# A deformable convolution with a mixture of experts behind it: GpSimd's transfers spaced evenly, experts' numbers loaded a block ahead, the end in another order, a block's rows turned ahead of the step's convolution

## The edit

- GpSimd: in an iteration of 36 gathers of patches, the eight gathers of a join (`collect`) stand at samples 1 to 17 and not 21 to 35, the eight scatters (`spread`) at 19 to 35 and not at 13 to 20 in a row, the four fills of a chunk's ends at 20 to 33 and not 21 to 24. A chunk's blocks may begin six steps later for it.
- Experts' numbers: TensorE loads those of a block when the block begins, in front of the result's product of the block before; the run-time check of their bounds is left out, on TensorE and on ScalarE.
- The end: a block that begins once the convolutions are over ("late") begins at every third step, and its stages stand four steps apart (turned at 0, first product at 4, second at 8, summed at 9, stored at 10, loaded at -5); before, it began at each step, with 0, 0, 1, 4, 5 and -2. The joins' iterations follow from the new plan. By `plan()` 52 blocks are late before and 56 with the change; the last block begins at step 772 before and 885 with it; the last groups are joined at iterations 43 to 48 before, 46, 47, 50 and 51 with it.
- TensorE: in a step `take_block` stands in front of the convolution of the pair before, and not behind it.

```diff
--- before.py
+++ after.py
@@ -58,6 +58,13 @@
 ZW = C + 16
 ZRING, WRING, HRING, YRING = 5, 2, 2, 3
 LOADS = 4
+CLAMPED = "list_blocks counts experts from 0 and takes the minimum with E - 1"
+
+
+
+COLLECT_AT = (1, 3, 5, 8, 10, 12, 14, 17)
+SPREAD_AT = (19, 21, 23, 26, 28, 30, 32, 35)
+FILL_AT = (20, 25, 29, 33)
 
 
 def constant_columns():
@@ -84,20 +91,29 @@
     begins, joins, step = [], [], -1
     last_b = FIRST[-1] + LAG_B
     for c, n in enumerate(CHUNKS):
-        ready = (FIRST[c] + n - 1 + LAG_R) * PAIRS + 12
+        ready = (FIRST[c] + n - 1 + LAG_R + 1) * PAIRS
         for _ in range(BLOCKS[c]):
             step = max(step + 1, ready)
-            while step // PAIRS < last_b and step % 3 == 2:
+            while step % 3 == 2 if step // PAIRS < last_b else step % 3:
                 step += 1
             begins.append(step)
-        done = (step + PAIRS - 1) // PAIRS
+        done = (step + (9 if step // PAIRS < last_b else 0) + PAIRS - 1) // PAIRS
         for _ in range(n):
             joins.append(max(done, joins[-1] + 1 if joins else 0))
     return begins, joins
 
 
 BEGINS, JOINS = plan()
-FETCH, RESULT, SUMMED, STORED = -2, 1, 4, 5
+
+
+
+FETCH, BEGUN, HIDDEN, RESULT, SUMMED, STORED = (-2, -5), (0, 0), (0, 4), (1, 8), (4, 9), (5, 10)
+OPENING, WEIGHTS_NEXT = (-2, -1), (0, 1)
+NUMBERED = (0, 6)
+
+
+def is_late(b):
+    return BEGINS[b] >= (FIRST[-1] + LAG_B) * PAIRS
 
 
 def build(nc, groups, xg, conv_w, conv_b, off_w, off_b, router_w, w1, b1, w2, b2,
@@ -347,7 +363,7 @@
         N_CONST = len(CONSTS) + CC * 3 + TILES
         N_PAD = 4 * TABLES
 
-        last = max(JOINS[-1] + 1, (BEGINS[-1] + STORED) // PAIRS) + 1
+        last = max(JOINS[-1] + 1, (BEGINS[-1] + STORED[1]) // PAIRS) + 1
 
         def active(i):
             on = {s: 0 <= i - lag < groups
@@ -370,7 +386,11 @@
 
         def block_at(i, j, phase):
 
-            return begins_at.get(i * PAIRS + j - phase)
+            return next(iter(blocks_at(i, j, phase)), None)
+
+        def blocks_at(i, j, phase):
+            found = [begins_at.get(i * PAIRS + j - phase[late]) for late in range(2)]
+            return [b for late, b in enumerate(found) if b is not None and is_late(b) == late]
 
         def chunk_of_block(b):
             return max(c for c in range(len(CHUNKS)) if BLOCK0[c] <= b)
@@ -386,7 +406,7 @@
 
         def block_bank(b):
 
-            return ps_t[1] if b % 2 and BEGINS[b] >= (groups + LAG_B) * PAIRS else ps_f
+            return ps_t[1] if b % 2 and is_late(b) else ps_f
 
         def before_in_bank(b):
 
@@ -479,7 +499,7 @@
                         bring_in(a)
                     if (b := block_at(i, j, STORED)) is not None:
                         store_block(b)
-                    if (b := block_at(i, j, FETCH)) is not None:
+                    for b in blocks_at(i, j, FETCH):
                         fetch_block(b)
                     if j == 10 and on["A"]:
                         keep_table(a)
@@ -581,16 +601,16 @@
                     nc.gpsimd.indirect_dma_start(
                         patch[:, n % GRING], None, table,
                         bass.IndirectOffsetOnAxis(idx_ring[:, g % RING, s:s + 1], 0)).then_inc(s_patch[n % GRING], 16)
-                    if 13 <= s < 13 + SLOTS and on["R"]:
-                        spread(s - 13)
-                    if s == 17 and on["M"]:
+                    if s in COLLECT_AT and on["O"]:
+                        collect(COLLECT_AT.index(s))
+                    if s == 16 and on["M"]:
                         rsqrt_tiles()
-                    if s == 19 and on["A"]:
+                    if s == 20 and on["A"]:
                         rsqrt_channels(a)
-                    if 21 <= s < 21 + ZROWS // ZDMAS and chunk_over:
-                        fill_ends(s - 21)
-                    if 21 <= s < 21 + 2 * SLOTS and s % 2 and on["O"]:
-                        collect((s - 21) // 2)
+                    if s in SPREAD_AT and on["R"]:
+                        spread(SPREAD_AT.index(s))
+                    if s in FILL_AT and chunk_over:
+                        fill_ends(FILL_AT.index(s))
 
             for a in range(LAG_B):
                 rsqrt_channels(a)
@@ -684,7 +704,8 @@
                         till = min(b + LOADS, BLOCK0[c + 1])
                         act.wait_ge(s_blk, c + 1)
                         _, got = nc.values_load_multi_w_load_instructions(
-                            block_e[0:1, b:till], engines=[mybir.EngineType.Activation], min_val=0, max_val=E - 1)
+                            block_e[0:1, b:till], engines=[mybir.EngineType.Activation], min_val=0, max_val=E - 1,
+                            skip_runtime_bounds_check_because=CLAMPED)
                         experts.update(zip(range(b, till), got))
                     return experts[b]
 
@@ -694,6 +715,10 @@
                         act.wait_ge(s_weights, 16 * len(WEIGHTS))
                     act.wait_ge(s_h, count(b - WRING + 1))
                     nc.scalar.copy(w1e[:, b % WRING].unsqueeze(1), w1s[:, bass.ds(e, 1)]).then_inc(s_w1e, 1)
+
+                def next_weights(b):
+                    if b + 1 < NBLOCKS and chunk_of_block(b + 1) == chunk_of_block(b):
+                        first_weights(b + 1)
 
                 def take_block(b):
                     act.wait_ge(s_zin_t, b + 1)
@@ -723,14 +748,17 @@
                         nc.scalar.activation(th[:], red[:, 3], ACT.Tanh, scale=0.5).then_inc(s_th, 1)
                     if j == 9 and on["P"]:
                         squash_mask(p)
-                    if (b := block_at(i, j, 0)) is not None:
+                    if (b := block_at(i, j, BEGUN)) is not None:
                         if b == 0:
                             first_weights(b)
                         take_block(b)
-                        if b + 1 < NBLOCKS and chunk_of_block(b + 1) == chunk_of_block(b):
-                            first_weights(b + 1)
+                        if not is_late(b):
+                            next_weights(b)
+                    if (b := block_at(i, j, HIDDEN)) is not None:
                         hidden_block(b)
-                    if (b := block_at(i, j, FETCH)) is not None and b and b in BLOCK0:
+                    if (b := block_at(i, j, WEIGHTS_NEXT)) is not None and is_late(b):
+                        next_weights(b)
+                    if (b := block_at(i, j, OPENING)) is not None and b and b in BLOCK0:
                         first_weights(b)
                     if j in (0, 1) and on["A"]:
                         take_channels(a, j)
@@ -1220,7 +1248,8 @@
                         till = min(b + LOADS, BLOCK0[c + 1])
                         pe.wait_ge(s_blk, c + 1)
                         _, got = nc.values_load_multi_w_load_instructions(
-                            block_e[0:1, b:till], engines=[mybir.EngineType.PE], min_val=0, max_val=E - 1)
+                            block_e[0:1, b:till], engines=[mybir.EngineType.PE], min_val=0, max_val=E - 1,
+                            skip_runtime_bounds_check_because=CLAMPED)
                         experts.update(zip(range(b, till), got))
                     return experts[b]
 
@@ -1239,13 +1268,15 @@
                 for j in range(PAIRS):
                     if on["B"]:
                         transpose_pair(j)
-                        if j:
-                            convolve_pair(j - 1)
-                    if (b := block_at(i, j, 0)) is not None:
+                    if (b := block_at(i, j, BEGUN)) is not None:
                         take_block(b)
+                    if on["B"] and j:
+                        convolve_pair(j - 1)
+                    if (b := block_at(i, j, NUMBERED)) is not None:
+                        expert_of(b)
                     if (b := block_at(i, j, RESULT)) is not None:
                         result_block(b)
-                    if (b := block_at(i, j, 0)) is not None:
+                    if (b := block_at(i, j, HIDDEN)) is not None:
                         hidden_block(b)
                     if j in (0, 1) and on["A"]:
                         turn_channels(a, j)
```

## The program it belongs to

```python
# conv: for each of 9 taps a bilinear sample of 4 corners at (py, px), which depend on the data
pout = conv2d(ln_c(x), p_weight, p_bias)            # 27 channels: 18 offsets, 9 masks
dy, dx, mask = offsets(pout), sigmoid(m)
sampled = bilinear_sample(ln_c(x), base_y + ky + dy, base_x + kx + dx) * mask
x = x + einsum('bckhw,ock->bohw', sampled, w) + bias

# ffn: t are the tokens of x
n = ln_t(t)
probs = softmax(n @ router_w.T)
rw, re = top_k(probs, 2); rw = rw / rw.sum(-1, keepdims=True)
out = n
for e in range(8):
    h = gelu(n @ w1[e] + b1[e], approximate=False)
    out = out + combine[:, e:e + 1] * (h @ w2[e] + b2[e])
t = t + out
```

## Baseline

| what | value |
|---|---|
| median of 3 runs | 3098.19 us (3097.29 to 3101.39) |
| the profiled execution | 3098.65 us, span 3096.7 us, granted TensorE clock 0.945 |
| busy, share of the span | TensorE 84%, its weight loads 68%, VectorE 69%, GpSimd 63%, ScalarE 49% |
| DMA | 868.16 MB, mean 280 GB/s |
| chain of waits that ended last | TensorE 58%, VectorE 11%, GpSimd 9%, issue 9%, DMA 7%, ScalarE 4% |

### One profiled run, no edit

The page is one execution under the profiler, slowest core; times in us unless marked ns, Lnnn a source line. Parts: engine busy times, 40 slices in busy tenths (PEclk is TensorE's granted clock), DMA queues, the critical chain, the costliest instruction groups (busy, mean ns, idle before and its releaser), DMA issues.

```text
span 3096.7 us, 54155 instructions
## 1 busy us (share of the span) xinstructions
PE 2602.5 (84%) x14164; PEld 2107.1 (68%) x14164; DVE 2144.1 (69%) x6795; ACT 1501.9 (49%) x3547; POOL 1940.9 (63%) x1842
## 2 busy tenths in 40 slices
PE   6687878987888979889799888999788888988776
PEld 3476657775777757777677767777677777776662
DVE  4787867677677777768677777778677777774322
ACT  3444435553555535555455535555355455554441
POOL 2577766567766576666766677666767676664314
PEclk9899889998999989999899989999899999999895
DMA  5998878888888878888888878898888898985433
GB/s 166 346 333 306 316 273 281 305 272 280 313 311 308 286 271 302 300 286 290 316 302 299 292 265 312 309 319 294 288 292 302 288 320 297 311 293 196 142 113 119
DMA packets 344289, 868.16 MB, mean 280 GB/s; under 512 B 45868, under 2 KB 162740, under 8 KB 343864
## 3 DMA queue, kind: packets, MB, share of 16 engines
q0 software_dynamic: 193664, 684.44, 63.2%
q1 hardware_dynamic: 150328, 180.28, 17.3%
HBM read 723.90 MB, written 140.65 MB: 279 GB/s over the span
## 4 chain that ended last, share of the span: by engine, by line
PE 58%; DVE 11%; POOL 9%; issue 9%; DMA 7%; ACT 4%; SPq 1%; ACTq 0%; POOLq 0%; DVEq 0%
PE ps_conv L1192 19%; PE ps_y L1234 10%; PE ps_f L1212 10%; DVE samp L886 6%; PE ps_t L1168 5%; DMA patch<-patch_table,idx_ring 5%; POOL patch L581 5%; PE ps_m L1125 4%; POOL z_rows L534 3%; PE ps_n L1304 2%; PE ps_f L1203 2%; ACT zinT L701 2%; PE ps_n L1267 1%; PE ps_n L1301 1%; ACT samp L671 1%
## 5 line engine op out<-in xcount | busy, mean ns | idle before, releaser
L886 DVE SCALAR_TENSOR_TENSOR samp<-patch,w_ring,samp 128x256 f32<-128x256 f32 x3456 | 1503.4, 478 | 432.3 <-ACT samp L671 428.7
L581 POOL DMA_INDIRECT patch<-patch_table,idx_ring x1152 | 1242.0, 1078 | 759.1 <-DVE samp L886 501.7
L1192 PE MATMUL ps_conv<-convw,sampT 128*128 128x256 f32 x4608 | 1156.6, 394 | 71.9 <-ACT sampT L678 71.5
L1192 PEld LDWEIGHTS ps_conv<-convw,sampT 128*128 128x128 f32 x4608 | 864.6, 199 | 180.8 <-ACT sampT L678 81.6
L671 ACT ACTIVATE samp<-patch,w_ring 128x256 f32<-128x256 f32 x1152 | 541.7, 512 | 347.8 <-DMA patch<-patch_table,idx_ring 344.2
L678 ACT COPY sampT<-ps_t 128x512 f32<-128x512 f32 x576 | 337.5, 586 | 336.7 <-PE ps_t L1168 335.0
L1234 PE MATMUL ps_y<-w2s,hT 128*128 x1304 | 357.9, 398 | 164.3 <-DVE yout L920 90.3
L1212 PE MATMUL ps_f<-zinT,w1e 128*128 128x128 f32 x2400 | 338.2, 285 | 104.7 <-ACT zinT L701 104.7
L1212 PEld LDWEIGHTS ps_f<-zinT,w1e 128*128 128x128 f32 x2400 | 309.1, 195 | 148.4 <-ACT zinT L701 140.3
L1168 PE MATMUL ps_t<-ident,samp 128*128 128x128 f32 x2304 | 365.3, 283 | 42.2 <-DVE samp L886 42.0
L1234 PEld LDWEIGHTS ps_y<-w2s,hT 128*128 128x128 f32 x1304 | 229.0, 192 | 239.0 <-issue 218.2
(11 more groups left out here) (158 smaller groups left out, 2032.3 us busy)
## 6 DMA issues: line engine op xcount, KB each, us to landing
zin<-z_rows SPq DMA_DIRECT2D x326, 136.0 KB
y_rows<-yout SPq DMA_DIRECT2D x326, 128.0 KB
patch_table<-xt SPq DMA_DIRECT2D x96, 256.0 KB
patch<-patch_table,idx_ring POOLq DMA_INDIRECT x1152, 6.2
xb<-xg SPq DMA_DIRECT2D x34, 512.0 KB, 6.8
out<-outT SPq DMA_DIRECT2D x32, 512.0 KB, 4.7
xa<-xg SPq DMA_DIRECT2D x26, 512.0 KB, 8.5
patch_table<-acc SPq DMA_DIRECT2D x16, 256.0 KB
```

The source lines that it names most:

```text
L581: nc.gpsimd.indirect_dma_start(patch[:, n % GRING], None, table, bass.IndirectOffsetOnAxis(idx_ring[:, g % RING, s:s + 1], 0)).then_inc(s_ ...
L886: ins = nc.vector.scalar_tensor_tensor(samp[:, n % SRING], src, w_ring[:, g % RING, c, s:s + 1], samp[:, n % SRING], ALU.mult, ALU.add)
L1192: ins = nc.tensor.matmul(dst, sampT[:, j % TRING, h, cc], convw[:, k, cc], start=False, stop=(k == TAPS - 1 and cc == CC - 1), skip_group_ ...
```

## Forecast, written ahead of the run

TensorE was taken to set the steady pace, with the sampling chain and DMA engines close behind. Half of 110 us of waits, 55 us, plus 39 us from the end gave 94 us: 3004 us, range 2960 to 3055 us.

## On the chip

Change in run time: -4.7%.

| what | before | after |
|---|---|---|
| median of 4 runs | 3098.13 us (3097.29 to 3101.39) | 2958.31 us (2944.54 to 2959.22) |
| ratio | | 0.953, 95% interval 0.9504 to 0.9556 |
| profiled execution, span | 3098.65, 3096.7 us | 2944.54, 2942.7 us |
| granted TensorE clock | 0.945 | 0.961 |
| last convolution matmul starts | 2846.1 us | 2716.6 us |

The profiled execution of after is the fastest of its four, 14 us under the median, so up to that much of what its trace shows beyond 140 us is chance. Two more executions of the changed kernel took 2945.23 and 2953.25 us; the ratio counts them too, the median of four does not.

A forecast was written before the change was run, and what follows sets the result against it.

The forecast's parts named there:

- GpSimd's spacing: Steady part: the even spacing of GpSimd's transfers, counted inside the halved 55 us, with no size of its own.
- a lump for the sampling chain: Steady part: with the sampling chain and DMA engines close behind TensorE, half of 110 us counted as gained, 55 us.
- The experts' numbers: Steady part: loading a block ahead removes 30 of 44.8 us of TensorE's "issue" ahead of the result's matmuls, before halving.
- The order of the turn: Steady part: turning rows ahead of the convolution removes 80 of 104.7 us of TensorE's wait for ScalarE's copy, before halving.
- Halving the steady gains: Steady part: only half of TensorE's 110 us of removed waits counted as gained, 55 us.
- The end: End of the kernel: 43 us from joins, 14 us back, about 10 us of idle time filled, 39 us gained.
- The step that carried it: The end: two groups, not six, joined after the last block; four joins at 10.7 us each give 43 us.
- 14 us for the joins: The end: four joins moved among the blocks each cost TensorE about 3.6 us at full clock, 14 us back.
- 10 for idle time filled: The end: the last chunk's rows, scattered while the chunk before is worked on, fill idle time, about 10 us.
- TensorE's idle time ahead of the second product: The end: ps_y's waits and "issue" idle called small, 38.6 us in all, and nothing counted for them.

## Review

### Why the prediction fell short: the spacing had no price, and two wrong sizes cancelled

The forecast was 3004 us from a gain of 94 us; 2958.31 us and a gain of 140 us were measured. Its direction held. The steady part, the stretch up to the last convolution, shrank by 129.5 us in the traces (2846.1 to 2716.6 us) where 55 us were forecast, while the end was sized about right. The main cause of the 46 us that were missed is the new place of GpSimd's transfers, above all of the eight gathers of a join: 38 us by the ratios that the forecast had put at nothing.

**GpSimd's spacing, counted as nothing, was worth 38 us.** This is the step that failed: the forecast put the spacing inside a lump for the sampling chain and gave it no price of its own. With all spacing put back the kernel took 2986.57 us, ratio 0.9653 against 0.953 (28 us more by the medians). What it gains by is hardly evenness. With only the scatters and fills put in a row, and the joins' gathers left early, the kernel took 2957.26 us, as fast as the changed one by the medians and 11 us slower by the ratios, about the uncertainty. With only the gathers put back to samples 21 to 35 it took 3023.78 us, 70 us more. VectorE sums a join's tiles at steps 10 to 16 of its program, the steps in which GpSimd's program issued those gathers: it waited 48.6 us for them with the spacing undone, and not at all in the changed kernel. The row that told this stood in the trace of before (200 to 2840 us), and the forecast looked at TensorE's waits alone:

```profile
DVE acc L1042 <- DMA ygot<-y_rows,yslot: 69.0, 23, 5.9
```

That this wait is the whole of the 38 us is not shown. With the gathers back, patches came later too (ScalarE waited 322.8 us for them, against 279.3), as GpSimd's half iteration then carried 33 transfers. With the scatters in a row ScalarE waited 311.2 us for patches at little or no loss, which speaks against that wait as the main part, but how the 70 us split between the two is open.

**The experts' numbers, counted as 15 us, were worth 38 us.** 30 of the 44.8 us of "issue" were taken as removed and then halved. "Issue" ahead of the second product did go from 44.8 to 0.2 us. With both halves of this part put back the kernel took 2986.65 us (28 us more by the medians), though TensorE's "issue" was only 15.2 us: the idle time was too small a measure of it. With the check of bounds alone put back it took 2979.82 us, and nearly all of the difference lay in the end (253.6 us against 226.1), where TensorE had gaps of up to 1.9 us in "issue" and, from 2784 to 2944 us, a granted clock of 0.90 in place of the 1.00 of the same stage in the changed kernel. ScalarE's 46.2 us of idle time at its own loads, with the check, cost at most 7 us in the steady part. The place of TensorE's load gave 27 us in the steady part by the traces of the two kernels that differ in it, both with the check, and 19 us of that went again in the end. What it is worth without the check was not measured.

**The order of the turn, counted as 40 us, was worth 18 us** (8 by the medians). The forecast took 80 of the 104.7 us of TensorE's waiting for zinT, ScalarE's copy of a block's turned rows, as removed. The wait fell by 57 us only, and the earlier turn met a wait of its own, 34.8 us for hT: the steady part's blocks share one bank of PSUM, and the turn of a block may not write it before ScalarE has read the last block's product out of it. The order put back alone gave 98.3 us for zinT, none for hT, and 18 us more time for a net of 16 us in waits. The missed step is that the diff moved `take_block` ahead, but not what it waits for. The Trainium skill, Perfetto Trace Analysis, Optimization Strategy, says that the same gap repeating on the engine that should be saturated can mean too little SBUF or PSUM for the next tile; this trace agrees, 73 gaps of at most 0.6 us.

So the two parts that the forecast priced in the steady part gave 56 us together by the ratios where 55 were forecast, but only by luck: one was 22 us too high, the other 23 us too low.

**Halving the steady gains was not borne out.** It rested on the DMA engines' share of 0.88, and they went to 0.92 and 325 GB/s in the same window. TensorE's idle time in the steady part fell by 79 us, and beyond that its matmuls became shorter, 177.1 ns in the mean in place of 180.0, at a granted clock of 0.97 in place of 0.96: some 36 us (an estimate from the two windows), for which the forecast had no term. Up to 12 us of it may be chance, as kernels with the same idle time had means of up to 178.1 ns.

**The end, counted as 39 us, was worth 42 us** (30 by the medians). With the end put back alone the kernel took 2988.67 us. The step that carried it held: six groups joined behind the last block took 81.1 us there, two took 37.4 us in the changed kernel, a difference of 44 us where 43 were forecast. The stretch from the last convolution to the last block, with four more joins among its blocks in the changed kernel, took 188.7 us against 182.2, so 6.5 us more; forecast were 14 us for the joins less 10 for idle time filled, so 4. TensorE's idle time ahead of the second product, which the forecast left at nothing, also fell, from 38.6 us before to 15.5. The whole end shrank by only 24.5 us in the traces, since four more blocks and a join fall into it; those are taken off the steady part, about 14 us (4 blocks of 2.57 us by the mean durations, and a join of 3.6).

The four parts put back one by one sum to 136 us (18, 38, 38 and 42) of 146 by the ratios, or to 95 of 140 by the medians, so 10 to 45 us of the gain are assigned to none of them. In the traces, 57 of the 79 us of TensorE's idle time are these parts (15 for the order, 20 for the numbers, 23 for the spacing). The rest stays open: the new plan of blocks was not put back alone, and the parts aren't independent. The gathers early alone, on the kernel before, took 3096.2 us, ratio 1.0017. With VectorE's wait gone the last convolution came 16 us earlier there, against 40 us for the whole of the spacing in the changed kernel, and the end, with one more join, was 13 us longer.

### What to carry to other kernels

Price a moved group of transfers by who waits for their data: here 69 us of VectorE's sums waiting for gathers issued in the same steps were in the trace, and issuing them in the later half of an iteration again, among the spaced scatters, cost 70 us, where putting the scatters in a row cost 11 at most. When work is moved ahead on an engine, ask what it waits for at its new place (a bank still being read), and subtract that new wait. Don't halve the waits that leave a busy engine (here TensorE, 87% from 2200 to 2700 us) because a partner is busy too (the DMA engines, 0.88): here its idle time fell by 79 us and its matmuls got shorter besides. Check each part of a sum and not the sum alone, since errors of 22 and 23 us cancelled here. At the end of a kernel let the serial tail of one chunk run among the blocks of the next, which turned 44 us of joins behind the last block into 6.5 us.

### What the hardware showed that was not expected

A gap of 1.36 us on TensorE behind one of 0.30 us, in a stage in which it was otherwise busy back to back, was followed by about 10 us in which its products took 2.08 and 1.92 us in place of 1.06 and 1.03, that is 1.2 GHz in place of 2.4. With the check of bounds back the granted clock from 2784 to 2944 us was 0.90, in the changed kernel's same stage 1.00; the end with those gaps, 12 us of "issue" in all, was 27 us longer. Not every gap was followed by a fall: after one of 1.58 us the products kept their 1.06 and 1.03 us. The Trainium skill, TensorE: Matmul & The Clock Gate, Part 1, says that the hardware sets the clock by how busy the array has been recently. This trace agrees in that the fall came behind the gaps; that a register load with its check costs more than its own length in this way is inferred here.

The DMA engines' share in a busy stretch rose from 0.88 to 0.92 and their rate from 304 to 325 GB/s while the kernel became faster.
